# Turning four products at a time and spreading the bf16 weight chunks over the passes

## The diff under test

Three things are changed. First, the products of four slots of a pass (three for the last group of a pass) are collected side by side, turned by four transposes behind one wait, and staged by one VectorE copy; the wait that frees a PSUM bank for the gate and up matmuls is now part of every second slot's first matmul. Second, the residual tiles 1 and 2 are requested after heads 10 and 12 of attention and not after its last head. Third, the 12 copied gate-and-up chunks are those at positions 15, 19, 23, 27, 31, 35, 39, 43, 47, 51, 55 and 63, and the other 52 are cast on the way.

```diff
--- before.py
+++ after.py
@@ -42,13 +42,16 @@
 
 LAST = [min(8 * (x + 1), 16 + x) - 1 for x in range(NE)]
 
-PRE = 52
-
 SG = (4, 7, 3, 5, 1, 0, 2, 6)
 
 SD = (3, 1, 0, 2)
 
 SETS = (8, 8, 4, 4)
+
+TURN = 4
+
+GROUPS = [(pp, s, min(s + TURN, NSLOT)) for pp in range(8) for s in range(0, NSLOT, TURN)]
+PER_PASS = len(GROUPS) // 8
 
 
 NPOS = 64 + 4 * 9
@@ -64,14 +67,12 @@
     return ("dn", q, x) if x < NE else ("sh", q, 0)
 
 
-def w_bf_at(pos):
-
-    kind, a, x = unit_at(pos)
-    return (a * NE + x if kind == "gu" else 64 + a * NE + x) - PRE
+W_BF = [p for p in range(NPOS)
+        if unit_at(p)[0] == "dn" or (p < 64 and (p % NE == 7 and p > 7 or p in (19, 27, 35, 43, 51)))]
 
 
 def cast_at(pos):
-    return pos < PRE or unit_at(pos)[0] == "sh"
+    return pos not in W_BF
 
 
 def fills(pos):
@@ -130,7 +131,7 @@
         dram("hs", [NSLOT * P, H], BF16, kind="Internal")
         dram("a_d", [7, P, NSLOT * P], BF16, kind="Internal")
         dram("base_d", [NTOK, H], F32, kind="Internal")
-        dram("w_bf", [96 - PRE, P, CHUNK], BF16, kind="Internal")
+        dram("w_bf", [len(W_BF), P, CHUNK], BF16, kind="Internal")
         dram("ash_d", [4, P, NTOK], BF16, kind="Internal")
         for q in range(4):
             dram(f"eo{q}", [NSLOT * P, 512], F32, kind="Internal")
@@ -235,7 +236,7 @@
         self.a_shd = self.a_sh[:4] + [sb(f"a_shd{m}", NTOK, BF16, 41216 + (m - 4) * 2048 if m < 7 else 192512) for m in range(4, 8)]
         self.a_stage = [sb(f"a_stage{i}", NSLOT * P, BF16, 192512 + i * 5888) for i in range(2)]
         self.sg = [sb(f"sg{i}", P, F32, 204288 + i * 512) for i in range(2)]
-        self.at = [sb(f"at{i}", P, BF16, 205312 + i * 256) for i in range(2)]
+        self.at = [sb(f"at{i}", TURN * P, BF16, 205312 + i * TURN * 256) for i in range(2)]
         self.a_sp = [sb(f"a_sp{m}", NSLOT * P, BF16, m * 5888) for m in range(7)] + [self.a_stage[1]]
         self.eo_st = [sb(f"eo_st{i}", 512, F32, 49152 + i * 2048) for i in range(6)]
         self.g1 = [sb(f"g1_{i}", 512, F32, 163840 + i * 4096) for i in range(4)]
@@ -371,8 +372,8 @@
         def to_bf16(i):
             if i >= 3:
                 e.wait_ge(self.pre_sem[i % 3], 16 * (i // 3))
-            pp, x = divmod(PRE + i, NE)
-            e.dma_start(out=d["w_bf"][i], in_=d["wgu"][pp, x] if pp < 8 else d["wdn"][pp - 8, x]).then_inc(self.pre_sem[i % 3], 16)
+            kind, a, x = unit_at(W_BF[i])
+            e.dma_start(out=d["w_bf"][i], in_=d["wgu"][a, x] if kind == "gu" else d["wdn"][a, x]).then_inc(self.pre_sem[i % 3], 16)
 
         e.wait_ge(self.xln_ready, 14)
         for i in range(18):
@@ -385,7 +386,7 @@
         e.wait_ge(self.pv_done, 8 * 16)
         e.dma_start(out=self.WoT[:, :].rearrange("p (k m) -> p k m", m=H),
                     in_=d["woT"].rearrange("(k p) m -> p k m", p=P)).then_inc(self.w_in["wo"], 16)
-        for i in range(30, 96 - PRE):
+        for i in range(30, len(W_BF)):
             to_bf16(i)
 
         def chunk(slot, src):
@@ -423,10 +424,11 @@
         for f in range(8):
             e.wait_ge(self.sgu_done, f + 1)
             sparse(SG[f])
-        for j in range(8, PRE):
-            if j >= 12:
-                self.slot_free(e, j)
-            sparse(j)
+        for j in range(8, 64):
+            if cast_at(j):
+                if j >= 12:
+                    self.slot_free(e, j)
+                sparse(j)
 
         def shared_down(q):
             pos = 64 + 9 * q + 8
@@ -471,8 +473,9 @@
         e.wait_ge(self.pv_done, 8 * 16)
         x_tile(0)
         e.dma_start(out=self.rmsw_row[:, :], in_=d["rmsw"][0:1, :].to_broadcast([P, H])).then_inc(self.w_in["rmsw"], 16)
-        e.wait_ge(self.pv_done, 8 * 32)
+        e.wait_ge(self.pv_done, 8 * 20)
         x_tile(1)
+        e.wait_ge(self.pv_done, 8 * 24)
         x_tile(2)
         for tc in range(8):
             e.wait_ge(self.x1_out, 4 * (tc + 1))
@@ -495,7 +498,7 @@
                         in_=d["base_d"][tc * P:(tc + 1) * P, q * 512:(q + 1) * 512]).then_inc(self.bt_in[n % NBT], 16)
 
         def chunk_in(pos):
-            i = w_bf_at(pos)
+            i = W_BF.index(pos)
             self.slot_free(e, pos)
             e.wait_ge(self.pre_sem[i % 3], 16 * (i // 3 + 1))
             slot = pos % RING
@@ -515,7 +518,7 @@
         slot_in(14)
         slot_in(15)
 
-        for pos in range(PRE, 76):
+        for pos in range(12, 76):
             if not cast_at(pos):
                 chunk_in(pos)
         e.wait_ge(self.gu_done, 8 * NSLOT)
@@ -525,7 +528,7 @@
             e.dma_start(out=self.a_shd[m][:, :], in_=d["ash_d"][m - 4]).then_inc(self.ash_dma, 16)
         for n in range(9):
             base_in(n)
-        e.wait_ge(self.atr_done, 8 * NSLOT)
+        e.wait_ge(self.atr_done, 8 * PER_PASS)
         base_in(9)
         more = iter(range(NBT, 32))
         for pos in range(76, NPOS):
@@ -685,7 +688,7 @@
             e.activation(self.sg[g % 2][:, :], self.bank(g % 4, P),
                          AF.Silu).then_inc(self.silu_out, 1)
             if pp >= 1 and s == 2:
-                e.wait_ge(self.ast_out, pp * NSLOT)
+                e.wait_ge(self.ast_out, pp * PER_PASS)
                 e.dma_start(out=self.d["a_d"][pp - 1], in_=self.a_stage[(pp - 1) % 2][:, :]).then_inc(self.ad_sem[(pp - 1) % 2], 16)
             m = s - 6
             if pp == 7 and 0 <= m < 7:
@@ -907,13 +910,13 @@
                 e.wait_ge(self.silu_out, 2 * f + half + 1)
                 e.tensor_mul(self.a_sh[f][:, half * 512:(half + 1) * 512], self.t1h[half][:, :],
                              self.bank(f % 2 * 4 + 2 + half)).then_inc(self.ash_out, 1)
-        def stage_out(g):
-            pp, s = divmod(g, NSLOT)
-            e.wait_ge(self.atr_done, g + 1)
-            if pp >= 2 and s == 0:
+        def stage_out(n):
+            pp, s0, s1 = GROUPS[n]
+            e.wait_ge(self.atr_done, n + 1)
+            if pp >= 2 and s0 == 0:
                 e.wait_ge(self.ad_sem[pp % 2], 16 * (pp // 2))
-            e.tensor_copy(self.a_stage[pp % 2][:, s * P:(s + 1) * P],
-                          self.bank_bf(4 + g % 2)[:, 0:P]).then_inc(self.ast_out, 1)
+            e.tensor_copy(self.a_stage[pp % 2][:, s0 * P:s1 * P],
+                          self.bank_bf(4 + n % 2)[:, 0:(s1 - s0) * P]).then_inc(self.ast_out, 1)
 
         def slot_half(s):
             e.wait_ge(self.slot_tr, 2 * s + 1)
@@ -923,14 +926,15 @@
         for g in range(8 * NSLOT):
             if g + 1 < NSLOT:
                 slot_half(g + 1)
+            n, i = g // NSLOT * PER_PASS + g % NSLOT // TURN, g % NSLOT % TURN
             e.wait_ge(self.silu_out, 16 + g + 1)
-            if g >= 2:
-                e.wait_ge(self.atr_done, g - 1)
-            e.tensor_mul(self.at[g % 2][:, :], self.sg[g % 2][:, :],
+            if i == 0 and n >= 2:
+                e.wait_ge(self.atr_done, n - 1)
+            e.tensor_mul(self.at[n % 2][:, i * P:(i + 1) * P], self.sg[g % 2][:, :],
                          self.bank(g % 4, 2 * P)[:, P:2 * P]).then_inc(self.at_ready, 1)
-            if g >= 1:
-                stage_out(g - 1)
-        stage_out(8 * NSLOT - 1)
+            if i == 1 and n >= 1:
+                stage_out(n - 1)
+        stage_out(8 * PER_PASS - 1)
 
         for q in range(4):
             for tc in range(8):
@@ -1175,12 +1179,16 @@
                 e.matmul(self.PS[:, 3584 + 64:3584 + 128], self.ones_sq[:, :], self.prior[:, 0:64], start=False, stop=True)
                 e.matmul(self.PS[:, 3584 + 128:3584 + 136], self.ones_sq[:, :], self.prior[:, 64:72],
                          start=True, stop=True).then_inc(self.rank_done, 1)
-        def at_turn(g):
-            e.wait_ge(self.at_ready, g + 1)
-            if g >= 2:
-                e.wait_ge(self.ast_out, g - 1)
-            e.transpose(self.bank_bf(4 + g % 2)[:, 0:P], self.at[g % 2][:, :],
-                        self.ident_bf[:, :]).then_inc(self.atr_done, 1)
+        def at_turn(n):
+
+            pp, s0, s1 = GROUPS[n]
+            e.wait_ge(self.at_ready, pp * NSLOT + s1)
+            if n >= 2:
+                e.wait_ge(self.ast_out, n - 1)
+            for i in range(s1 - s0):
+                ins = e.transpose(self.bank_bf(4 + n % 2)[:, i * P:(i + 1) * P], self.at[n % 2][:, i * P:(i + 1) * P],
+                                  self.ident_bf[:, :])
+            ins.then_inc(self.atr_done, 1)
 
         def chunk_here(pos):
             slot = pos % RING
@@ -1237,19 +1245,19 @@
             if s < NE:
                 chunk_here(pp * NE + s)
             off, first, reg = expert_chunk(8 * pp, s)
-            if g >= 4:
-                e.wait_ge(self.at_ready, g - 3)
             for k in range(16):
                 ins = moving(self.bank(g % 4, 256), self.hTs[s][:, k * P:(k + 1) * P],
                              off, first + k * 512, 256, start=(k == 0), stop=(k == 15))
+                if k == 0 and g >= 4 and g % 2 == 0:
+                    ins._wait_ge(self.at_ready, g - 2)
```

(10 more changed lines are left out.)

## The program it belongs to

```python
x = x + attention(layernorm(x))        # 16 heads of 128, latents of 512, H = 2048
h = layernorm(x); h = rmsnorm(h)
top2, weights = softmax_topk(h @ router_w)          # 8 experts
g, u = h @ w_gate[e], h @ w_up[e]                   # [2048 x 1024] per expert
moe = sum over the two experts of weight * ((silu(g) * u) @ w_down[e])
shared = (silu(h @ sw_gate) * (h @ sw_up)) @ sw_down
x = x + moe + shared
```

## Baseline

| | |
|---|---|
| time, median of 3 | 1700.06 us (1697.14 to 1701.09) |
| profiled execution | 1698.45 us; span of its slowest core 1696.8 us |
| spans of the 8 cores | 1685.9 to 1696.8 us |
| TensorE busy in matmuls | 1433.0 us (84%) |
| gate-and-up matmuls (L1213, from ring and hTs) | 377.8 us, x2944, 271 ns each |
| down matmuls (L1213, from ring and a_sp) | 162.7 us, x628, 396 ns each |
| chunks cast on the way, to landing | 52 at 20.9 us (median) |
| chunks from the bf16 copy, to landing | 44 at 14.9 us (median) |

### Profiler output for the unedited kernel

One profiled execution on the slowest core, in us unless ns is written; L12 is line 12 of the kernel. 1 busy time (PEld: TensorE's weight loads), 2 busy tenths in 40 slices (PEclk: granted clock), 3 DMA queues, 4 the chain that ended last, 5 costly groups with the idle time before them and its releaser, 6 DMA issues.

```text
span 1696.8 us, 30816 instructions; the slowest of 8 cores (1685.9 to 1696.8 us)
## 1 busy us (share of the span) xinstructions
PE 1433.0 (84%) x9590; PEld 822.1 (48%) x9709; DVE 519.8 (31%) x1175; ACT 601.3 (35%) x848; POOL 160.2 (9%) x242
## 2 busy tenths in 40 slices
PE   1779866988899888997898699999999989977773
PEld 1334222455566553443345576676677654333231
DVE  5672798511111113553201221111111110121234
ACT  4544753298899871332101231111111112211110
POOL 2000000000000000000400000000000000313143
PEclk9989899999999999998999899999999999998887
DMA  9979999999659999845999778999884689999997
GB/s 231 226 183 135 113 108 111 209 115 109 100 111 164 110 109 134 216 155 124 263 216 244 158 120 150 176 174 179 150 197 161 239 261 287 347 286 310 254 290 227
DMA packets 92079, 316.04 MB, mean 186 GB/s; under 512 B 10784, under 2 KB 38432, under 8 KB 72480
## 3 DMA queue, kind: packets, MB, share of 16 engines
q0 software_dynamic: 30720, 161.93, 61.5%
q1 hardware_dynamic: 45232, 117.45, 21.9%
q10 hardware_dynamic: 15984, 34.69, 5.6%
HBM read 376.82 MB, written 113.80 MB: 289 GB/s over the span
## 4 chain that ended last, share of the span: by engine, by line
PE 59%; DMA 18%; issue 9%; DVE 8%; ACT 3%; another core or an unknown queue 1%; POOL 0%; DVEq 0%; ACTq 0%; POOLq 0%; SPq 0%
PE PS L1213 22%; DMA eo<-eo_st 9%; PE PS L1059 7%; PE PS L1079 7%; PE PS L1167 7%; PE PS L1109 4%; PE PS L1021 3%; PE PS L972 3%; DMA ash_d<-a_sh 3%; DMA x_t<-x_full 2%; PE PS L1182 2%; DMA ring<-w_bf 2%; DMA x_in<-x_full 1%; DVE stats L719 1%
## 5 line engine op out<-in xcount | busy, mean ns | idle before, releaser
L1213 PE MATMUL PS<-ring,hTs 128*128 x2944 | 377.8, 271 | 22.5 <-issue 19.0
L1213 PEld LDWEIGHTS PS<-ring,hTs 128*128 128x128 bf16 x2944 | 282.2, 96 | 105.0 <-issue 40.7
L635 ACT ACTIVATE A_T<-PS,ebias 128x1024 bf16<-128x1024 f32 x256 | 263.4, 1112 | 80.8 <-PE PS L1059 80.1
L1213 PE MATMUL PS<-ring,a_sp 128*128 x628 | 162.7, 396 | 32.7 <-DMA ring<-w_bf 20.3
L1079 PE MATMUL PS<-V,A_T 128*128 128x129 bf16 x2048 | 167.0, 226 | 20.8 <-issue 20.4
L1079 PEld LDWEIGHTS PS<-V,A_T 128*128 128x128 bf16 x2048 | 140.5, 100 | 89.5 <-issue 40.1
L685 ACT ACTIVATE sg<-PS 128x128 f32<-128x128 f32 x184 | 51.0, 277 | 361.0 <-PE PS L1213 361.0
L929 DVE TENSOR_TENSOR at<-sg,PS 128x128 bf16<-128x128 f32 x184 | 53.0, 288 | 361.0 <-ACT sg L685 361.0
L1059 PE MATMUL PS<-q,K 128*128 128x512 bf16 x462 | 147.1, 392 | 15.5 <-issue 10.4
L705 ACT ACTIVATE eo_st<-PS 128x512 f32<-128x512 f32 x92 | 54.8, 597 | 220.1 <-DMA eo<-eo_st 156.2
L1213 PEld LDWEIGHTS PS<-ring,a_sp 128*128 128x128 bf16 x644 | 64.6, 101 | 118.0 <-issue 52.4
(11 more groups left out here) (177 smaller groups left out, 1299.3 us busy)
## 6 DMA issues: line engine op xcount, KB each, us to landing
ring<-wgu POOLq DMA_DIRECT2D x52, 1024.0 KB, 20.9
ring<-w_bf SPq DMA_DIRECT2D x44, 1024.0 KB, 14.9
w_bf<-wdn POOLq DMA_DIRECT2D x32, 1024.0 KB, 29.1
eo<-eo_st ACTq DMA_DIRECT2D x92, 256.0 KB
x_in<-x_full SPq DMA_DIRECT2D x16, 1024.0 KB, 10.3
w_bf<-wgu POOLq DMA_DIRECT2D x12, 1024.0 KB, 28.7
hs<-zero SPq DMA_DIRECT2D x23, 512.0 KB, 8.0
hTs<-hs SPq DMA_DIRECT2D x23, 512.0 KB, 32.1
```

What stands on the lines that cost most here:

```text
L635: e.activation(self.A_T[:, third], self.PS[:, half], AF.Exp, bias=self.ebias[:, 0:1], scale=SCL).then_inc(self.exp_out, 1)
L1213: ins = e.matmul(out, stat, self.ring_bytes[:, bass.ds(at + first, 2 * width)].bitcast(BF16), **flags)
```

## On the chip

The edit saved 2.8% of the run time.

The changed kernel takes 1651.28 us (median of 4, 1645.15 to 1656.49); the kernel before, on the same chip, 1700.57 us. The ratio is 0.9715, with a 95% interval of 0.967 to 0.9761: 49 us, or 2.9%, faster. Where no core is named, rows are of the slowest core, core 2 before and core 0 after. The profiled execution's slowest core has a span of 1651.1 us.

The account below looks back on a forecast made before the run. The prediction took TensorE to set the pace in the gate-and-up stage. Its terms, 22 (transposes) + 12 (issue) - 5 (given back) + 5 (early tiles) = 34 us saved, gave 1666 us, range 1650 to 1685.

Parts of the forecast that it names:

- the right limit: Gate-and-up stage: TensorE sets the pace, never waiting for a weight chunk; 22.5 us idle before the matmuls, 19.0 of it issue.
- Grouped transposes: Gate-and-up stage: four transposes behind one wait cost about 0.10 us a slot, not 0.22; 0.12 on 184 slots saves 22 us.
- Issue gaps: Gate-and-up matmuls: with three of four waits gone from TensorE's queue, addresses are worked out ahead, saving 12 of 19 us.
- Given back: About 5 us lost in the first gate-and-up pass, which ends on token-tile transfers, and on a weight chunk here or there.
- Early residual tiles: Projection: removes 4.53 us idle before the second tile's, may shorten the slow matmul group behind it (5.99 us); 5 us together.
- The spread of copied chunks as what lets the stage run faster: Gate-and-up stage: mixing cast and copied chunks evens the DMA load, 1.01 and 0.48 before, though near its limit.
- The down stage keeps its length: Down stage: all of the 34 us saved lies ahead of it; it just starts earlier, at unchanged length.
- The way to end on the other side: Gate-and-up: faster passes wait for cast chunks, late casts delay first down chunks, gain eaten, near 1706 us; slower given 0.04.

## Review

### Why the prediction was right in kind, and what it sized too small

The kernel went from 1700.57 to 1651.28 us; 1666 was forecast, within 1650 to 1685. **The main cause is that TensorE gets through a slot of the gate-and-up stage faster because there is less in its queue beside the matmuls.** A pass of 23 slots (the third) fell from 52.9 to 46.4 us, 2.30 to 2.02 a slot, and the stage, by the median of the cores, from 478.3 to 433.9 us: 44.4 of 49 us, where the forecast had 29 for this stage. Two edits share it. With one transpose per slot put back alone, the changed kernel was 29.9 us slower; with the bank wait put back alone as an instruction of its own, 19.2 us slower. In both, the 95% intervals of the ratios lie clear of the changed kernel's. The forecast had the right limit and the right two edits; what it sized too small were its two terms for them.

- *Grouped transposes, forecast at 22 us (0.12 a slot).* Right in kind, too small. The forecast priced them by their own rows: 0.22 us for a lone transpose, 0.067 for one of sixteen in a row. The undo costs 29.9 us, 0.16 for each of 184 slots. In the code a lone transpose also brings two waits and a signal of its own, which that price left out; how the 0.16 us divides among them was not tested. Nor was the 0.22 the transpose's own price: in the first pass of the kernel before, the next work started 0.06 us behind the start of a lone transpose.
- *Issue gaps (idle time of TensorE without an event waited for), of which 12 of 19 us were forecast as saved because fewer waits let addresses be worked out ahead.* This is the term that was mis-sized most, because the forecast counted only idle time that the profile shows. The gaps fell by 17 us (19.0 to 2.1), and the matmuls themselves came closer together as well: their busy time went from 377.8 to 370.0 us. With the bank wait put back, only 6.6 us of gaps stood in the trace, and yet eight slots at the same place of a pass took 2.16 and not 2.07 us each, for a wait that held TensorE up nowhere. The forecast also did not see where the gaps were: 15.8 of the 19.0 us stood in the three passes in which each slot's address takes two more operations.
- *Why an entry in the queue costs time here.* The matmuls read weights at an address that is worked out from a register, and the trace shows an address operation for each. With fixed addresses, and all else the same, four slots took 7.21 us; with addresses from registers they took 7.85 to 7.97, some 8.28 where waits for chunks stand among them, and 8.62 to 8.82 in a pass with two more address operations a slot. That the matmuls themselves are slow when their address comes from a register is ruled out by two stretches: 16 of them took 1.74 us in the first pass of the changed kernel, with 16 transposes of fixed addresses between one slot and the next, and 1.9 to 2.1 us in the passes behind it; and with the spread taken out, four slots right behind a wait for a chunk took 7.29 us, at a DMA share of 1.02. So in passes 2 to 8 TensorE was held by the handing out of its instructions and not by the matmuls. That the extra cost of waits and lone transposes comes from there as well is the reading that fits all these rows; it would be shown outright by putting them back beside fixed addresses, which no run did. The Trainium skill says in "Perfetto Trace Analysis" (Per-engine timelines) that an instruction carried out by the sequencer alone keeps the sequencer through its wait and execution, while a matmul with its wait is pushed into a queue and leaves it free for the next; the 19.2 us between the two ways of waiting agree with that, though the number of waits differs too.
- *Given back, forecast at 5 us in the first pass.* Right, if a little large: the wait for token tiles there went from 17.0 to 20.6 us by the median of the cores (13.2 to 18.6 from one kernel's slowest core to the other's).
- *Early residual tiles, forecast at 5 us for 4.53 us of idle time before a tile's projection and the slow group behind it.* The size came out, 4.3 us off the projection stage by the median of the cores, but not by the way that was forecast, so part of that is luck. The idle time stood before the third tile's projection (the forecast calls it the second's) and is gone, but TensorE then waits 5.07 us on the slowest core before the fifth tile's, which the forecast did not look for. With late tiles put back the stage was longer (166.5 us on four cores, against 158.4 to 160.1 there in three runs with early tiles on the same chip); the whole time did not settle it (0.4%, with overlapping intervals).
- *The spread of copied chunks as what lets the stage run faster.* Right by the waits. Alone, in the kernel before, it changed nothing (ratio 1.0012, 0.9993 to 1.0032). With it taken out of the changed kernel, TensorE waited 8.5 to 13.1 us for cast chunks, by core, in a stage that has at most 1.1 us of such waits otherwise, and the stage was 13.4 us longer, some 3 of which may be the other chip's; the whole time was 0.6% longer by its middle value, with intervals that overlap.
- *The down stage keeps its length.* Nearly: 273.2 to 277.8 us. Its two largest waits of TensorE on the slowest cores moved from 13.4 and 20.3 to 24.3 and 15.2 us; why the sum is some us longer was not tested.
- *The way to end on the other side (1706 us, chunks that come too late).* It did not happen, but it was near: faster still, with fixed addresses, TensorE waited 31.5 us for cast chunks on the slowest core, so the transfers bound the stage right behind the time that the change reached (ratio 0.963 in one execution, against 0.9715).

The undone parts add up to more than 49 us (29.9 + 19.2 + 9.9 + 7.1 = 66.1). The spread is worth something only once TensorE is fast, which can account for 9.9 of the excess of 17; the rest was not followed up, and the 7.1 is within the noise.

### What to carry to other kernels

When an engine's matmuls stand further apart than they do elsewhere in the same trace, look at what else its queue holds: count waits, address operations and lone small matmuls for each tile, put the wait on the matmul itself and collect the small work in groups. A stretch of the same trace in which the same matmuls run closer together, as in the first pass here, tells whether it is the queue or the matmuls. Price such entries by the spacing from start to start of the large work, not by their own busy time or by the idle time that the profile shows. Relieving a second resource can be worth nothing alone and become needed as soon as the first one is faster, so test it in the faster kernel too.

### What the runs showed of the hardware that was not expected

- Waits that held TensorE up nowhere cost it 0.09 us a slot as instructions of their own, one per slot and not one per two slots (2.16 against 2.07 us), in a queue that works out one address per matmul.
- With a fixed address the 256-column matmuls, at a granted clock of 1.00 (2.4 GHz), run at 0.109 us each: four slots in 7.21 us, less some 0.22 for the four transposes, over 64. With an address from a register they also ran at 0.109 us in the first pass of the changed kernel (16 in 1.74 us), but took 0.125 us from one slot to the next in the fourth pass (8.29 us, less 0.26, over 64). The rows of the changed kernel's line 1221 on the queue of weight loads (instructions, and duration in ns as min/median/max) count one such operation for each of its 2944 gate-and-up and 736 down matmuls:

```profile
L1221 PEldq ALU_OP  x3680: 3/32/709, 908.3 to 1600.0; - x194
```

  The Trainium skill gives 262 cycles at 2.4 GHz for an isolated matmul of 256 columns in "TensorE: Matmul & The Clock Gate" (Back-to-back issue gap), 0.109 us as an estimate; the run with fixed addresses agrees with that, at 0.109 us in a stream.
- Two more address operations for a slot of 16 matmuls made it 0.2 us longer: 23 slots took 57.2 us with 21 such slots among them and 52.9 without before the change, and 50.2 with 18 and 46.4 without after it. With fixed addresses both stretches took 41.5 us.
- A DMA share of 1.01 was no proof of a bound: the kernel before showed it with no wait of TensorE for a chunk, and evened out to 0.94 it was no faster. Nor was it proof of room: TensorE, once faster and with the spread taken out, waited 13.0 us for cast chunks at shares up to 1.02.
